# Time mixing: the output weights from two relus of one exponent, with the kept weights in PSUM

## What was changed

The maximum q and the exponents that GpSimd formed are dropped. TensorE forms four exponents: k - pp (of the next step) for e2b, and k - pp (of the step before) for the output weights, for each of the two tiles. With d = u + k - pp, ScalarE writes relu(d) and relu(-d) to SBUF and takes e1 = exp(-relu(d)) and e2 = exp(-relu(-d)) of them; each exponential waits for its relu. The kept weights e1b are written by ScalarE to PSUM banks 1 and 2, and the scans of bb and aa read them there. The order of VectorE's work changes: both scans of a tile stand together, and the second tile's scans and product stand ahead of the first reciprocal. The two short runs of `keep_clock` between the numerators go.

```diff
-    q = place(DT, B, T)
-    d_out = place(B, T)
     minus_ident = place(P)
-    d_next = place(DT, 2, B, T)
+    minus_first = place(DT)
+    d_next = place(DT, B, T + 1)
+    over = place(DT, 2, B, T)
     e_out = place(DT, 2, B, T)
-    e_next = place(DT, 2, B, T + 1)
+    e_new = place(DT, B, T + 1)
...
-    d_ps, d_last_ps, den_ps, num_ps = [bank[3], bank[1]], bank[0], [bank[4], bank[5]], [bank[6], bank[7]]
+    new_ps, out_ps = [bank[3], bank[5]], [bank[4], bank[0]]
+    e_keep = [bank[i][:, 0:B * (T + 1)].rearrange("p (b t) -> p b t", b=B) for i in (1, 2)]
+    den_ps, num_ps = [bank[6], bank[7]], [bank[3], bank[5]]
...
+    EXPS = (("kept", 0), ("new", 0), ("kept", 1), ("over_sum", 0), ("out_sum", 0), ("new", 1), ("over_value", 0),
+            ("out_value", 0), ("over_sum", 1), ("out_sum", 1), ("over_value", 1), ("out_value", 1))
+
+    def exped_at(name, ct):
+        return EXPS.index((name, ct)) + 1
...
+            nc.gpsimd.memset(e_new[:, ct, :, 0:1], 0.0).then_inc(starts, 1)
+            nc.gpsimd.memset(d_next[:, ct, :, 0:1], LOW).then_inc(starts, 1)
...
-        def next_weights(ct):
-            act.wait_ge(dve_exponents, ct + 1)
-            nc.scalar.activation(e_next[:, ct, 0, :, 1:T + 1], d_next[:, ct, 0, :, :], ACT.Exp, bias=w[:, ct:ct + 1])\
-                .then_inc(next_done, 1)
-            act.wait_ge(pool_exponents, 2 * ct + 1)
-            nc.scalar.activation(e_next[:, ct, 1, :, 1:T + 1], d_next[:, ct, 1, :, :], ACT.Exp).then_inc(next_done, 1)
+        def kept(ct):
+            act.wait_ge(kept_exponents, ct + 1)
+            act.wait_ge(starts, STARTS)
+            nc.scalar.activation(flat(e_keep[ct]), flat(d_next[:, ct, :, :]), ACT.Exp, bias=w[:, ct:ct + 1])\
+                .then_inc(exped, 1)
+
+        def new(ct):
+            act.wait_ge(pe_exponents, 2 * ct + 1)
+            nc.scalar.activation(e_new[:, ct, :, 1:T + 1],
+                                 new_ps[ct][:, 0:BT].rearrange("p (b t) -> p b t", b=B), ACT.Exp).then_inc(exped, 1)
 
         def out_sum(ct):
-            if ct < DT - 1:
-                act.wait_ge(pool_exponents, 2)
-                exponent = flat(d_out)
-            else:
-                act.wait_ge(pe_exponents, DT + 1)
-                exponent = d_last_ps[:, 0:BT]
-            nc.scalar.activation(flat(e_out[:, ct, 0, :, :]), exponent, ACT.Exp).then_inc(out_done, 1)
+            act.wait_ge(pe_exponents, 2 * ct + 2)
+            nc.scalar.activation(flat(over[:, ct, 0, :, :]), out_ps[ct][:, 0:BT], ACT.Relu, bias=first[:, ct:ct + 1])\
+                .then_inc(exped, 1)
+            act.wait_ge(exped, exped_at("over_sum", ct))
+            nc.scalar.activation(flat(e_out[:, ct, 0, :, :]), flat(over[:, ct, 0, :, :]), ACT.Exp, scale=-1.0)\
+                .then_inc(exped, 1)
 
         def out_value(ct):
-            act.wait_ge(pe_exponents, ct + 1)
-            nc.scalar.activation(flat(e_out[:, ct, 1, :, :]), d_ps[ct][:, 0:BT], ACT.Exp, bias=first[:, ct:ct + 1])\
-                .then_inc(out_done, 1)
-
-        next_weights(0)
+            act.wait_ge(minus_done, 2)
+            nc.scalar.activation(flat(over[:, ct, 1, :, :]), out_ps[ct][:, 0:BT], ACT.Relu, scale=-1.0,
+                                 bias=minus_first[:, ct:ct + 1]).then_inc(exped, 1)
+            act.wait_ge(exped, exped_at("over_value", ct))
+            nc.scalar.activation(flat(e_out[:, ct, 1, :, :]), flat(over[:, ct, 1, :, :]), ACT.Exp, scale=-1.0)\
+                .then_inc(exped, 1)
+
+        kept(0)
+        new(0)
+        kept(1)
         out_sum(0)
+        new(1)
         out_value(0)
-        next_weights(1)
+        out_sum(1)
         out_value(1)
-        out_sum(1)
 
...
-        def next_value(ct):
-            pool.wait_ge(pp_done, ct + 1)
-            tt(d_next[:, ct, 1, :, :], k_of(ct), pp[:, ct, :, 1:T + 1], ALU.subtract).then_inc(pool_exponents, 1)
-
-        def out_sum(ct):
-            pool.wait_ge(q_done, ct + 1)
-            tt(d_out, pp[:, ct, :, 0:T], q[:, ct, :, :], ALU.subtract).then_inc(pool_exponents, 1)
-
         def next_weighted(ct):
-            pool.wait_ge(next_done, 2 * ct + 2)
-            tt(ev_next[:, ct, :, 1:T + 1], e_next[:, ct, 1, :, 1:T + 1], v_of(ct), ALU.mult).then_inc(ev_next_done, 1)
-
-        next_value(0)
-        out_sum(0)
-        next_value(1)
+            pool.wait_ge(exped, exped_at("new", ct))
+            tt(ev_next[:, ct, :, 1:T + 1], e_new[:, ct, :, 1:T + 1], v_of(ct), ALU.mult).then_inc(ev_next_done, 1)
+
+        def value_out(ct):
+            pool.wait_ge(exped, exped_at("out_value", ct))
+            tt(ev_out[:, ct, :, :], e_out[:, ct, 1, :, :], v_of(ct), ALU.mult).then_inc(num_done[ct], 1)
+
+        def sum_out(ct):
+            pool.wait_ge(exped, exped_at("out_sum", ct))
+            pool.wait_ge(scanned, 2 * ct + 2)
+            tt(num[:, ct, :, :], e_out[:, ct, 0, :, :], aa[:, ct, :, 0:T], ALU.mult).then_inc(num_done[ct], 1)
+
         next_weighted(0)
         next_weighted(1)
         for ct in range(DT):
-            pool.wait_ge(out_done, out_value_at[ct])
-            tt(ev_out[:, ct, :, :], e_out[:, ct, 1, :, :], v_of(ct), ALU.mult).then_inc(num_done[ct], 1)
-            pool.wait_ge(out_done, out_sum_at[ct])
-            pool.wait_ge(scanned, scan_aa_at[ct])
-            tt(num[:, ct, :, :], e_out[:, ct, 0, :, :], aa[:, ct, :, 0:T], ALU.mult).then_inc(num_done[ct], 1)
+            value_out(ct)
+            sum_out(ct)
...
-        def exponents(ct):
+        def kept_exponent(ct):
             dve.wait_ge(pp_done, ct + 1)
-            nc.vector.scalar_tensor_tensor(q[:, ct, :, :], k_of(ct), first[:, ct:ct + 1], pp[:, ct, :, 0:T],
-                                           ALU.add, ALU.max).then_inc(q_done, 1)
-            tt(d_next[:, ct, 0, :, :], pp[:, ct, :, 0:T], pp[:, ct, :, 1:T + 1], ALU.subtract).then_inc(dve_exponents, 1)
+            tt(d_next[:, ct, :, 1:T + 1], pp[:, ct, :, 0:T], pp[:, ct, :, 1:T + 1], ALU.subtract).then_inc(kept_exponents, 1)
 
         def scan_bb(ct):
-            dve.wait_ge(next_done, 2 * ct + 2)
-            nc.vector.tensor_tensor_scan(flat(bb[:, ct, :, :]), flat(e_next[:, ct, 0, :, :]), flat(e_next[:, ct, 1, :, :]),
+            dve.wait_ge(exped, max(exped_at("kept", ct), exped_at("new", ct)))
+            nc.vector.tensor_tensor_scan(flat(bb[:, ct, :, :]), flat(e_keep[ct]), flat(e_new[:, ct, :, :]),
                                          0.0, ALU.mult, ALU.add).then_inc(scanned, 1)
 
         def scan_aa(ct):
             dve.wait_ge(ev_next_done, ct + 1)
-            nc.vector.tensor_tensor_scan(flat(aa[:, ct, :, :]), flat(e_next[:, ct, 0, :, :]), flat(ev_next[:, ct, :, :]),
+            nc.vector.tensor_tensor_scan(flat(aa[:, ct, :, :]), flat(e_keep[ct]), flat(ev_next[:, ct, :, :]),
                                          0.0, ALU.mult, ALU.add).then_inc(scanned, 1)
 
         def weigh(ct):
-            dve.wait_ge(out_done, out_sum_at[ct])
-            dve.wait_ge(scanned, scan_bb_at[ct])
+            dve.wait_ge(exped, exped_at("out_sum", ct))
+            dve.wait_ge(scanned, 2 * ct + 1)
             tt(den[:, ct, :, :], e_out[:, ct, 0, :, :], bb[:, ct, :, 0:T], ALU.mult).then_inc(den_done[ct], 1)
...
         dve.wait_ge(ln["hi_done"], (s + 1) * B)
         maximum(0)
-        exponents(0)
+        kept_exponent(0)
         maximum(1)
-        exponents(1)
+        kept_exponent(1)
         scan_bb(0)
+        scan_aa(0)
         weigh(0)
         scan_bb(1)
-        scan_aa(0)
+        scan_aa(1)
+        weigh(1)
         invert(0)
-        weigh(1)
-        scan_aa(1)
         divide(0)
         invert(1)
         divide(1)
...
-    def pe_exponents_of(pe, ct):
+    def pe_new_exponents(pe, ct):
 
         if ct == 0:
             pe.wait_ge(minus_done, 1)
-        pe.wait_ge(q_done, ct + 1)
-        out = d_ps[ct][:, 0:BT].rearrange("p (b t) -> p b t", b=B)
+        pe.wait_ge(pp_done, ct + 1)
+        out = new_ps[ct][:, 0:BT].rearrange("p (b t) -> p b t", b=B)
         nc.tensor.matmul(out, ident[:, :], k_of(ct), start=True, stop=False)
-        nc.tensor.matmul(out, minus_ident, q[:, ct, :, :], start=False, stop=True).then_inc(pe_exponents, 1)
-
-    def pe_last_exponents(pe):
-
-        ct = DT - 1
-        out = d_last_ps[:, 0:BT].rearrange("p (b t) -> p b t", b=B)
-        nc.tensor.matmul(out, ident[:, :], pp[:, ct, :, 0:T], start=True, stop=False)
-        nc.tensor.matmul(out, minus_ident, q[:, ct, :, :], start=False, stop=True).then_inc(pe_exponents, 1)
+        nc.tensor.matmul(out, minus_ident, pp[:, ct, :, 1:T + 1], start=False, stop=True).then_inc(pe_exponents, 1)
+
+    def pe_out_exponents(pe, ct):
+
+        out = out_ps[ct][:, 0:BT].rearrange("p (b t) -> p b t", b=B)
+        nc.tensor.matmul(out, ident[:, :], k_of(ct), start=True, stop=False)
+        nc.tensor.matmul(out, minus_ident, pp[:, ct, :, 0:T], start=False, stop=True).then_inc(pe_exponents, 1)
 
     def pe_denominator_first(pe, ct):
```

(38 more changed lines are left out.)

## The program it belongs to

```python
def _wkv(time_decay, time_first, k, v):
    w = -jnp.exp(time_decay)
    u = time_first
...
    def step(carry, kv_t):
        aa, bb, pp = carry
        kt, vt = kv_t
        ww = u + kt
        q = jnp.maximum(pp, ww)
        e1 = jnp.exp(pp - q)
        e2 = jnp.exp(ww - q)
        y_t = (e1 * aa + e2 * vt) / (e1 * bb + e2)
        ww2 = pp + w
        q2 = jnp.maximum(ww2, kt)
        e1b = jnp.exp(ww2 - q2)
        e2b = jnp.exp(kt - q2)
        new_carry = (e1b * aa + e2b * vt, e1b * bb + e2b, q2)
        return (new_carry, y_t)
```

## Baseline

| | |
|---|---|
| time, median of 2 runs | 225.2 us (224.93 to 225.47) |
| time of the profiled execution | 223.42 us |
| span of its slowest core, which is shown (all cores 216.0 to 221.6) | 221.6 us |
| busy in the span: TensorE, VectorE, GpSimd, ScalarE | 194.0, 172.2, 122.5, 108.8 us |
| chain that ended last: TensorE, VectorE, GpSimd | 53%, 24%, 9% |
| the stage on this core, from the first maximum scan (193.58) to the end of the second division (207.21) | 13.6 us |

### Profiler output for the unedited kernel

One profiled execution on the slowest core, in us unless ns is written; L12 is line 12 of the kernel. 1 busy time (PEld: TensorE's weight loads), 2 busy tenths in 40 slices (PEclk: granted clock), 3 DMA queues, 4 the chain that ended last, 5 costly groups with the idle time before them and its releaser, 6 DMA issues.

```text
span 221.6 us, 4089 instructions; the slowest of 8 cores (216.0 to 221.6 us)
## 1 busy us (share of the span) xinstructions
PE 194.0 (88%) x1322; PEld 170.1 (77%) x1322; DVE 172.2 (78%) x401; ACT 108.8 (49%) x363; POOL 122.5 (55%) x130
## 2 busy tenths in 40 slices
PE   6994999989964989999998989999999998659881
PEld 6851765666854989999887979999999997637760
DVE  0398679885579539676967899988999977699874
ACT  2007758886722065308341776875876855131020
POOL 3095375776486527916943368676677742156221
PEclk9998599999996699999999999999999999997997
DMA  5967980000789940482930425997987000000001
GB/s 114 259 190 228 260 311 11 0 0 3 190 254 229 309 138 1 92 281 88 309 113 0 152 87 160 278 259 251 276 225 264 4 0 4 0 0 0 0 3 47
DMA packets 19845, 29.90 MB, mean 135 GB/s; under 512 B 3024, under 2 KB 9456, under 8 KB 19824
## 3 DMA queue, kind: packets, MB, share of 16 engines
q1 hardware_dynamic: 19824, 29.64, 45.5%
HBM read 29.34 MB, written 0.29 MB: 134 GB/s over the span
## 4 chain that ended last, share of the span: by engine, by line
PE 53%; DVE 24%; POOL 9%; issue 6%; DMA 5%; SPq 1%; ACT 1%; DVEq 0%; POOLq 0%
PE scores L92 15%; PE bank L325 5%; PE bank L1014 4%; PE scores L468 4%; PE scores L81 4%; PE bank L1409 3%; DMA a_wv_raw<-in_a_wv 3%; DVE a_w_full L1149 3%; DMA p_w<-in_a_w 2%; POOL ln_rstd L172 2%; DVE X L144 2%; POOL m_w_lo L857 2%; PE bank L757 2%; PE bank L1399 2%; PE scores L1380 2%
## 5 line engine op out<-in xcount | busy, mean ns | idle before, releaser
L400 ACT ACTIVATE a_probs<-scores,a_negmax 128x128 f32<-128x128 f32 x64 | 22.5, 383 | 7.7 <-DVE a_negmax L407 7.7
L857 POOL TENSOR_TENSOR m_w_lo<-m_w_raw,m_w_hi 128x1024 fp32r<-128x1024 f32 x8 | 19.0, 2373 | 10.2 <-ACT m_w_hi L849 9.7
L390 POOL TENSOR_TENSOR a_scaled<-a_probs,a_factor 128x1024 f32<-128x1024 f32 x8 | 17.5, 2182 | 12.2 <-DVE a_factor L437 12.2
L1174 POOL TENSOR_TENSOR a_w_lo<-a_w_full,a_w_hi 128x512 fp32r<-128x512 f32 x16 | 21.3, 1334 | 3.7 <-ACT a_w_hi L1164 3.7
L172 POOL TENSOR_TENSOR ln_rstd<-ln_var_eps,minus_half 128x1 f32<-128x1 f32 x12 | 6.9, 585 | 27.6 <-DVE ln_var_eps L132 27.6
L1246 POOL TENSOR_TENSOR a_normed<-a_probs,a_recip 128x256 f32<-128x256 f32 x16 | 11.4, 710 | 18.4 <-DVE a_recip L1307 18.4
L1149 DVE TENSOR_TENSOR a_w_full<-a_w_raw 128x512 f32<-128x512 f32 x16 | 18.5, 1156 | 0.9 <-DMA a_w_raw<-in_a_w 0.9
L1267 ACT ACTIVATE a_probs<-scores,a_negmax 128x128 f32<-128x128 f32 x32 | 11.5, 364 | 15.2 <-DVE a_negmax L1296 15.2
L1903 PE MATMUL scores<-ones 128*128 128x128 f32 x112 | 16.0, 292 | 1.1 <-DVE ones L2054 1.1
L325 PEld LDWEIGHTS bank<-p_xT,p_w 128*128 128x128 f32 x80 | 13.7, 260 | 3.8 <-issue 2.3
L325 PE MATMUL bank<-p_xT,p_w 128*128 128x128 f32 x80 | 15.5, 362 | 0.9 <-DMA p_xT<-in_xT 0.7
(11 more groups left out here) (245 smaller groups left out, 624.4 us busy)
## 6 DMA issues: line engine op xcount, KB each, us to landing
a_w_raw<-in_a_w SPq DMA_DIRECT2D x16, 512.0 KB, 5.7
m_w_raw<-in_m_w SPq DMA_DIRECT2D x8, 512.0 KB, 6.7
a_wv_raw<-in_a_wv SPq DMA_DIRECT2D x8, 512.0 KB, 6.7
a_o_raw<-in_a_wo SPq DMA_DIRECT2D x16, 256.0 KB, 4.1
c_toep<-c_rows_dram SPq DMA_DIRECT2D x1, 2048.0 KB, 10.9
m_w_down<-in_m_down SPq DMA_DIRECT2D x8, 256.0 KB, 5.8
p_w<-in_a_w SPq DMA_DIRECT2D x5, 256.0 KB, 5.5
n_wo<-in_a_wo SPq DMA_DIRECT2D x1, 512.0 KB, 4.3
```

Source lines behind the costliest of these rows:

```text
L390: nc.gpsimd.tensor_tensor(scaled[:, u % 2, :, :], probs[:, u % 3, :, :], factor[:, u % 2, :].unsqueeze(2).broadcast_to([P, R, T]), ALU.mult)\
L400: nc.scalar.activation(probs[:, k % 3, r, :], s_all[k % 2][:, r * T:(r + 1) * T], ACT.Exp, bias=negmax[:, k % 2, r:r + 1], accum_out=sums[ ...
L857: nc.gpsimd.tensor_tensor(w_lo[:, e % RING, :, :], w_raw[:, e % RAW, :, :], w_hi[:, e % RING, :, :].bitcast(F32), ALU.subtract).then_inc(w ...
L1174: nc.gpsimd.tensor_tensor(w_lo[:, h % RING, :, :], w_full[:, h % 2, :, :], w_hi[:, h % RING, :, :].bitcast(F32), ALU.subtract).then_inc(wl ...
```

## Forecast, written ahead of the run

The prediction took VectorE to set the pace of time mixing, which runs alone near the kernel's end. Removed 3.1 us less 1.0 us coming back gave 2.1 us, from 225.2 to 223.1 us, range 221.5 to 225.0.

## On the chip

The kernel now needs 1.0% less time.

| | before | after |
|---|---|---|
| median of all executions | 225.47 us (37) | 223.64 us (38) |
| ratio after / before, 95% interval | | 0.9895 (0.987 to 0.992) |
| profiled execution | 223.42 us | 224.03 us |
| span of its slowest core | 221.6 us | 221.1 us |
| the stage, first maximum scan to end of second division | 13.6 us on all eight cores | 10.8 us on six cores, 12.2 us on cores 1 and 2 |

Some executions of either kernel fall into a slower state at a lower clock; the ratio compares the others alone, which after the change took 221.5 to 224.6 us. By it the change takes 1.05% off, 0.0105 x 225.47 = 2.4 us (1.8 to 2.9). The two profiled executions don't show that: single executions of one kernel differ by more than the effect. What the change did has to be read in the stage itself, whose length repeats to 0.02 us from core to core, cores 1 and 2 after the change set apart.

The account below looks back on a forecast made before the run.

Parts of the forecast that it names:

- What bounds the stage: Time mixing, near the kernel's end: VectorE sets the pace, 13.6 us; what leaves it shortens the span almost one for one.
- What is removed: Time mixing on VectorE: the maxima and the stretching by GpSimd's subtractions go, about 3.1 us in all.
- two maxima of 1.05 us: VectorE in time mixing: the two maxima with the bonus are removed, 1.05 us each, so 2.1 us.
- a scan and a subtraction that GpSimd's subtractions stretched: VectorE in time mixing: second maximum scan from 1.21 to 0.70 us, second subtraction from 0.90 to 0.41; 0.5 + 0.5 us.
- What comes back: Time mixing: waits and the contention that stays, GpSimd multiplying beside the scans, put at 1.0 us.
- the tenth activation: ScalarE in time mixing: second denominator product waits for it, some 6.4 us after the start; VectorE gets there after about 6.2.
- The rival: ScalarE in time mixing: relu and exponential share no table, up to eight reloads at 1.28 us; 232 us; slower by over 2%: 0.04.

## Afterwards

### Why the prediction was right, and where its terms were off

The prediction was 223.1 us from 225.2, a gain of 2.1 us; measured is a ratio of 0.9895 (0.987 to 0.992), or 2.4 us of 225.47. The main cause is that VectorE sheds 2.9 us at the start of the stage of time mixing: from 5.16 us to 2.22 us until its two exponents are done. Little of that comes back on cores whose TensorE keeps its clock, since the kept weights now lie in PSUM, out of GpSimd's way: the stage went from 13.63 to 10.79 us there, and only to 12.17 with the kept weights put back into SBUF.

**What bounds the stage.** The prediction took VectorE as the pace of the stage, so that what leaves it shortens the span nearly one for one. For the start the runs bear it out. With GpSimd's subtractions left out of the old kernel, the start (first scan to the end of the second subtraction) and the stage both lost 1.66 us. With the maxima, the subtractions or both put back into the new kernel, the start grew by 1.28, 0.79 and 2.86 us and the stage by 1.03, 0.64 and 2.61. The near match of the whole change, 2.94 us off the start and 2.84 off the stage, is a balance all the same: with the kept weights back in SBUF the start was as short, and only 1.46 us left the stage.

**What is removed.** Predicted: 2.1 us for two maxima of 1.05 us, and 0.5 + 0.5 us for a scan and a subtraction that GpSimd's subtractions stretched; 3.1 us in all, measured 2.94. The sum was right. How it splits depends on which goes first. A maximum is 0.49 us of work: that is what it took when it was put back into the new kernel with GpSimd idle, and what it fell to in the old kernel when GpSimd's subtractions were left out. With the subtractions beside it, it took 1.05 us in both kernels. From the new kernel with both put back (a stage of 13.40 us), leaving out the maxima alone took off 1.97 us, close to the 2.1 predicted; leaving out the subtractions alone took off 1.58 us; leaving out both took off 2.61. So 0.94 us go with whichever leaves first: they are the price of the two engines' work standing side by side, and the prediction put them down to the maxima alone.

The Trainium skill states on the page "SBUF — State Buffer", section "Who interferes with whom", that a VectorE instruction with two SBUF inputs contends with a GpSimd instruction that reads SBUF, and one with at most one SBUF input, outside the 2-port performance modes, does not. The runs here agree with both halves: 0.49 against 1.05 us for the maximum, and 0.69 against 1.12 us for a scan with one operand in PSUM or both in SBUF.

**What comes back.** Predicted: 1.0 us of waits and of contention between the scans and GpSimd's products. On cores with the full clock this term was mis-sized. But for one product of VectorE (0.79 us instead of 0.43) the contention did not stay: the scans that read the kept weights in PSUM took 0.69 us beside GpSimd. With the kept weights put back into SBUF two scans took 1.12 and 1.11 us, the stage was 12.17 us instead of 10.79, and 1.5 us of the shorter start came back. So the forecast of 1.0 us left out what the place of the kept weights is worth. The waits were small too: VectorE idled twice for 0.17 us between the first scan and the first reciprocal, and the tenth activation, for which the second product of the denominators waits, ended 5.7 us after the first scan, not 6.4. So on cores with the full clock 0.1 us came back, not 1.0. Even this is a balance: the four scans of bb and aa took 0.92 us less than before (2.77 against 3.69), the two products for the denominators 0.44 us more, and waits and gaps between instructions make up the rest. VectorE's new order has its part: with the old order the stage was 11.20 us.

**What was not foreseen.** In the new kernel the first products of the stage follow at once on the products of ones ahead of it, and a weight that VectorE waits for hangs on them. On two of eight cores in the profiled execution the granted clock of TensorE had fallen to half just before; the products took 1.06 us instead of 0.59, VectorE waited 1.48 us instead of 0.17, and the stage was 12.20 us, so that 1.4 of the 2.8 us were lost again. In the kernel before, the clock also fell on some cores, without a trace in the length of the stage, 13.6 us on all eight: on one of them it was at half for the first 2 us of the stage, the first product for the exponents took 1.19 us instead of 0.67, and ScalarE waited 0.36 us for the result, VectorE not at all. The time is that of the slowest core, so a loss on some cores counts in some executions. That 2.4 us stand in the ratio, between the 1.4 and the 2.8 of the stage, fits this, but how much of it the clock took is only argued: no run took the fall of the clock away. So it is in part luck that 2.1 and 2.4 us lie so close: the 1.0 us for waits and contention was 0.9 us too large on six of the eight cores, and on the other two the loss by the clock, for which the prediction had no term, more than made up for that.

**The rival.** The strongest way to the other side was that relu and exponential don't share a function table, with reloads of 1.28 us. The trace after has the three loads that it had before. The Trainium skill says on the page "ScalarE: Activation LUTs", section "Table sets: the hidden batching unit", that cheap functions such as relu appear in every set; the trace agrees.

**What stays open.** With the maxima and GpSimd's subtractions put back, the new kernel had a stage of 13.40 us, only 0.23 under the kernel before, although the kept weights in PSUM and the new order are worth 1.4 and 0.4 us in the new kernel. The rows show a part of it: behind the start the four scans of bb and aa took 0.97 us less than in the kernel before, but the two products for the denominators took 0.43 us more, and waits and gaps most of the rest. These gains don't simply add up, and no run separated what the longer way through four exponents and twelve activations costs. No run put back the two short runs of products of ones either; in the profiled execution the granted clock was full without them from 6.5 us after the first scan to the end of the stage, on all eight cores.

### What to carry to other kernels

Before pricing an instruction of VectorE by its row, look at what GpSimd does at the same microsecond: 1.05 us in the trace were 0.49 us of work and 0.56 us of collision. Removing either of the two takes the collision away, and its price can be counted once only, so a plan to remove "expensive" work should ask first whether the neighbour can go. Where VectorE and GpSimd must work side by side, an operand of VectorE in PSUM took the collision away (0.69 instead of 1.12 us for a scan), at no cost that showed in the scan itself. When work that had slack moves to the head of a chain, its variations come along: TensorE's half clock cost the stage of the kernel before nothing and the new one 1.4 us.

### What the runs showed of the hardware

- The collision does not always fall on VectorE. In the old kernel a maximum on VectorE starts at 194.31 us and GpSimd's subtraction at 194.36: VectorE took 1.05 us, GpSimd 0.73. With the kept weights in SBUF a scan starts at 192.08 us and GpSimd's product at 192.12: VectorE took its 0.70 us and GpSimd 1.13. With the same 0.04 or 0.05 us between the starts the loser was once the one, once the other.
- A scan of 258 elements took 0.69 us whether its first operand lay in SBUF or in PSUM, and the exponential of the kept weights, two sequences with their start columns, took 0.48 us into PSUM against 0.51 us with the kept weights put back into SBUF.
- The clock of TensorE fell on some cores and not on others with the same instructions ahead of it: ten product records of ones, 1.59 us idle, four transposes and twelve more records of ones, on core 1, where the granted clock fell to 0.50, as on core 5, where it stayed at 1.00.
